# Sums of a factorization tower: two layers in one reduction, values stored one plane after another

## The diff under test

`zs`, the buffer from which the sums are taken, was 128 partitions x 128 rows x 8 values, with the 8 values of a row side by side. It becomes 16 planes of 128 rows each. Of layers 0 and 1 the two chunks of a pair no longer lie on different partitions: layer 0 takes partitions 0 to 63 and layer 1 partitions 64 to 127, with all 16 coordinates along the free dimension, and `take` writes them in two instructions of 64 partitions. One reduction over 16 planes then gives the sums of both layers, straight in the tower's input. Layer 2 keeps its form with 8 planes, a copy of one half and an add; the copy goes to the PSUM bank `stage`, and stands after the next group's `x0_out` in ScalarE's order. `w_sq_first` shares memory with `h1`.

```diff
-        zs = sb("zs", [P, P, 2 * DC])
-        zvec = sb("zvec", [P, 3, P])
-        zcross = sb("zcross", [P, 2, P])
+        zs = sb("zs", [P, 4 * DC, P])
+        zvec = sb("zvec", [P, P])
...
             def take(g, layer, p):
                 if layer == 2:
                     act.wait_ge(blocks_used, used[4 * g + 2 + p, 3])
-                if p == 0 and 3 * g + layer > 0:
-                    act.wait_ge(zvec_ready, 3 * g + layer)
+                    if p == 0:
+
+                        act.wait_ge(zvec_ready, 2 * g + 1)
+                    nc.scalar.activation(
+                        zs[:, DC * p:DC * (p + 1), 0:SIZES[g]],
+                        acc[:, BANK[layer][p], 0:cols(g)].rearrange("p (q b) -> p q b", q=DC), ACT.Relu,
+                    ).then_inc(taken, 1)
+                    return
+                if layer == 0 and p == 0 and g > 0:
+
+                    act.wait_ge(zvec_ready, 2 * g)
+                for c in range(2):
+                    first = DC * (2 * p + c)
+                    last = nc.scalar.activation(
+                        zs[H * layer:H * (layer + 1), first:first + DC, 0:SIZES[g]],
+                        acc[H * c:H * (c + 1), BANK[layer][p], 0:cols(g)].rearrange("p (q b) -> p q b", q=DC), ACT.Relu)
+                last.then_inc(taken, 1)
+
+            def cross(g):
+
+                if g + 2 < G:
+                    act.wait_ge(x0_in_sbuf, g + 3)
+                else:
+                    act.wait_ge(y_ready, g)
+                act.wait_ge(zvec_ready, 2 * g + 2)
                 nc.scalar.activation(
-                    zs[:, 0:SIZES[g], DC * p:DC * (p + 1)].rearrange("p b q -> p q b"),
-                    acc[:, BANK[layer][p], 0:cols(g)].rearrange("p (q b) -> p q b", q=DC), ACT.Relu,
-                ).then_inc(taken, 1)
-
-            def cross(g):
-                act.wait_ge(zvec_ready, 3 * g + 3)
-                if g > 0:
-                    act.wait_ge(mlp_in_ready, g)
-                for layer, first, tile in MLP_ROWS:
-                    other = H - first
-                    last = nc.scalar.activation(
-                        zcross[first:first + H, tile, 0:SIZES[g]], zvec[other:other + H, layer, 0:SIZES[g]], ACT.Copy)
-                last.then_inc(zcross_ready, 1)
+                    stage[0:H, 0:SIZES[g]], zvec[H:P, 0:SIZES[g]], ACT.Copy).then_inc(zcross_ready, 1)
...
                 xk_tiles(4 * g + 1)
-                if g > 0:
-                    cross(g - 1)
                 if g > 1:
                     y_out(g - 2)
                 take(g, 0, 0)
                 take(g, 0, 1)
                 if g + 1 < G:
                     x0_out(g + 1)
+                if g > 0:
+                    cross(g - 1)
...
-            def add_coordinates(g, layer):
-                dve.wait_ge(taken, 6 * g + 2 * layer + 2)
-                if layer == 0 and g > 0:
+            def add_first_layers(g):
+                dve.wait_ge(taken, 6 * g + 4)
+                if g > 0:
+                    dve.wait_ge(h1_done, g)
+                nc.vector.tensor_reduce(
+                    mlp_in[:, 0, 0:SIZES[g]], zs[:, :, 0:SIZES[g]].rearrange("p s b -> p b s"), AX.X, ALU.add).then_inc(zvec_ready, 1)
+
+            def add_last_layer(g):
+                dve.wait_ge(taken, 6 * g + 6)
+                if g > 0:
 
                     dve.wait_ge(mlp_in_ready, g)
-                nc.vector.tensor_reduce(zvec[:, layer, 0:SIZES[g]], zs[:, 0:SIZES[g]], AX.X, ALU.add).then_inc(zvec_ready, 1)
+                nc.vector.tensor_reduce(
+                    zvec[:, 0:SIZES[g]], zs[:, 0:2 * DC, 0:SIZES[g]].rearrange("p s b -> p b s"), AX.X, ALU.add).then_inc(zvec_ready, 1)
 
             def add_chunks(g):
+                dve.wait_ge(zvec_ready, 2 * g + 2)
                 dve.wait_ge(zcross_ready, g + 1)
-                if g > 0:
-                    dve.wait_ge(h1_done, g)
-                for layer, first, tile in MLP_ROWS:
-                    rows = slice(first, first + H)
-                    to = mlp_in[rows, tile if tile == 0 else 1 + g % 2, 0:SIZES[g]]
-                    last = nc.vector.tensor_tensor(
-                        to, zvec[rows, layer, 0:SIZES[g]], zcross[rows, tile, 0:SIZES[g]], ALU.add)
-                last.then_inc(mlp_in_ready, 1)
+                nc.vector.tensor_tensor(
+                    mlp_in[0:H, 1 + g % 2, 0:SIZES[g]], zvec[0:H, 0:SIZES[g]], stage[0:H, 0:SIZES[g]], ALU.add,
+                ).then_inc(mlp_in_ready, 1)
 
             def iteration(g):
                 if g > 0:
-                    add_coordinates(g - 1, 2)
+                    add_last_layer(g - 1)
...
-                add_coordinates(g, 0)
...
                     if j == 1:
-                        add_coordinates(g, 1)
+                        add_first_layers(g)
```

More of the change, by code:

```diff
@@ L44 @@
 BANK = [(0, 1), (2, 0), (1, 2)]
-MLP_ROWS = [(0, 0, 0), (1, H, 0), (2, 0, 1)]
 def build(nc, dense_t, ids, tables, w0_a, w0_b, w0_squares, w0_squares_first, w1, w2, wt1, bt1, wt2, bt2, wt3, out):
@@ L71, in build @@
         w_sq = sb("w_sq", [P, 2, H])
-        w_sq_first = sb("w_sq_first", [P, CHUNKS, H])
         w_cin = sb("w_cin", [P, 2, KT, H])
@@ L78, in build @@
         bt2_s = sb("bt2_s", [P, F2 // P])
-        zs = sb("zs", [P, P, 2 * DC])
-        zvec = sb("zvec", [P, 3, P])
-        zcross = sb("zcross", [P, 2, P])
+        zs = sb("zs", [P, 4 * DC, P])
+        zvec = sb("zvec", [P, P])
         mlp_in = sb("mlp_in", [P, 3, P])
         h1 = sb("h1", [P, F1 // P, P])
+        w_sq_first = h1[:, 0:2].rearrange("p i (c k) -> p (i c) k", k=H)
         h2 = sb("h2", [P, F2 // P, P])
@@ L734, in first_layer0, with add_chunks @@
                         ).then_inc(z_ready, 1)
-            def add_coordinates(g, layer):
-                dve.wait_ge(taken, 6 * g + 2 * layer + 2)
-                if layer == 0 and g > 0:
-                    dve.wait_ge(mlp_in_ready, g)
-                nc.vector.tensor_reduce(zvec[:, layer, 0:SIZES[g]], zs[:, 0:SIZES[g]], AX.X, ALU.add).then_inc(zvec_ready, 1)
-            def add_chunks(g):
-                dve.wait_ge(zcross_ready, g + 1)
+            def add_first_layers(g):
+                dve.wait_ge(taken, 6 * g + 4)
                 if g > 0:
                     dve.wait_ge(h1_done, g)
-                for layer, first, tile in MLP_ROWS:
-                    rows = slice(first, first + H)
-                    to = mlp_in[rows, tile if tile == 0 else 1 + g % 2, 0:SIZES[g]]
-                    last = nc.vector.tensor_tensor(
-                        to, zvec[rows, layer, 0:SIZES[g]], zcross[rows, tile, 0:SIZES[g]], ALU.add)
-                last.then_inc(mlp_in_ready, 1)
+                nc.vector.tensor_reduce(
[3 more added lines that the diff above has]
+                if g > 0:
+                    dve.wait_ge(mlp_in_ready, g)
+                nc.vector.tensor_reduce(
+                    zvec[:, 0:SIZES[g]], zs[:, 0:2 * DC, 0:SIZES[g]].rearrange("p s b -> p b s"), AX.X, ALU.add).then_inc(zvec_ready, 1)
+            def add_chunks(g):
+                dve.wait_ge(zvec_ready, 2 * g + 2)
+                dve.wait_ge(zcross_ready, g + 1)
+                nc.vector.tensor_tensor(
+                    mlp_in[0:H, 1 + g % 2, 0:SIZES[g]], zvec[0:H, 0:SIZES[g]], stage[0:H, 0:SIZES[g]], ALU.add,
+                ).then_inc(mlp_in_ready, 1)
             def iteration(g):
                 if g > 0:
-                    add_coordinates(g - 1, 2)
+                    add_last_layer(g - 1)
                 for j in range(4):
@@ L785, in _ @@
                 iteration(g)
-            add_coordinates(G - 1, 2)
+            add_last_layer(G - 1)
             add_chunks(G - 1)
```

## What the kernel has to compute

```python
e = stack([tbl_f[ids[:, f]] for f in range(32)], axis=1)        # (2048, 32, 16)
x0, xk, outs = e, e, []
for W in (W0, W1, W2):                                          # (32, 32 or 64, 64)
    xk = relu(einsum('bmd,bhd,mhk->bkd', x0, xk, W))            # (2048, 64, 16)
    outs.append(sum(xk, axis=2))                                # the sums over the coordinates
z = concatenate(outs, axis=1)                                   # (2048, 192)
h = concatenate([z, dense_ctx], axis=1)                         # (2048, 208)
h = maximum(h @ W_top1 + b_top1, 0)
h = maximum(h @ W_top2 + b_top2, 0)
y = h @ W_top3
```

## Baseline

| | us |
|---|---|
| time, median of 3 (lowest to highest) | 1205.94 (1204.53 to 1208.21) |
| the profiled execution's own time | 1202.48 |
| its span | 1200.7 |
| TensorE busy in the span | 1114.9 (93%) |
| VectorE busy | 1119.4 (93%) |
| ScalarE busy | 718.1 (60%) |
| GpSimd busy | 953.4 (79%) |
| products on VectorE, 477 instructions | 1039.1 |
| sums over coordinates on VectorE, 48 instructions | 57.7 |
| chain that ended last: TensorE / VectorE / issue | 56% / 29% / 10% |

### Its profile

How to read it: one execution, slowest core, us unless ns; L and a number is a source line. 1 busy time by engine, 2 the same in 40 slices (tenths; PEclk the granted TensorE clock), 3 DMA queues, 4 the chain that set the end, 5 groups by cost and what they waited for, 6 DMA issues and landing times.

```text
span 1200.7 us, 14707 instructions
## 1 busy us (share of the span) xinstructions
PE 1114.9 (93%) x5376; PEld 418.6 (35%) x5376; DVE 1119.4 (93%) x580; ACT 718.1 (60%) x1249; POOL 953.4 (79%) x626
## 2 busy tenths in 40 slices
PE   0179999999999999999999999999999999999997
PEld 0023333343333334333333433333343433334333
DVE  0189999999999999999999999999999999999993
ACT  0045575766657565665756666575667657566762
POOL 7778878888888988888898888889888888946511
PEclk9989999999999999999999999999999999999999
DMA  3366535254643626464462546446263644616200
GB/s 97 124 221 196 155 110 180 82 188 145 191 159 106 198 70 188 144 199 152 124 189 69 185 137 205 145 130 208 55 194 118 205 145 129 215 50 209 91 1 1
DMA packets 67026, 171.35 MB, mean 143 GB/s; under 512 B 14380, under 2 KB 23484, under 8 KB 66956
## 3 DMA queue, kind: packets, MB, share of 16 engines
q1 hardware_dynamic: 49244, 161.74, 38.2%
q0 software_dynamic: 16384, 4.23, 5.6%
q10 hardware_dynamic: 1328, 4.47, 0.9%
HBM read 161.98 MB, written 8.40 MB: 142 GB/s over the span
## 4 chain that ended last, share of the span: by engine, by line
PE 56%; DVE 29%; issue 10%; POOL 2%; ACT 2%; DMA 1%; DVEq 0%; SPq 0%; ACTq 0%
PE acc L470 44%; DVE z L712 27%; PE acc L429 6%; PE stage L494 3%; POOL looked_up L324 2%; DVE zvec L741 2%; PE stage L483 1%; PE acc L443 1%; ACT xk L574 1%; PE stage L484 1%; DMA x_b<-x_scratch 1%; DVE z L731 0%; DMA x_scratch<-x_t 0%; PE stage L400 0%; DMA looked_up<-tbl,idx 0%
## 5 line engine op out<-in xcount | busy, mean ns | idle before, releaser
L712 DVE TENSOR_TENSOR z<-x_b,xk 128x2048 f32<-128x2048 f32 (+1 forms) x477 | 1039.1, 2241 | 5.2 <-ACT xk L574 5.0
L470 PE MATMUL acc<-z,w_cin 128*64 128x512 f32 x3764 | 900.5, 597 | 21.7 <-DVE z L712 18.9
L324 POOL DMA_INDIRECT looked_up<-tbl,idx x512 | 489.2, 955 | 148.9 <-issue 144.4
L470 PEld LDWEIGHTS acc<-z,w_cin 128*64 128x64 f32 x3764 | 300.2, 138 | 588.8 <-issue 559.6
L580 ACT ACTIVATE xk<-acc 32x512 f32<-32x512 f32 x512 | 288.8, 564 | 76.5 <-DVE z L712 70.0
L340 POOL TENSOR_TENSOR zp<-x_b,rep 128x2048 f32<-128x2048 f32 x60 | 273.0, 4575 | 6.0 <-issue 2.3
L574 ACT ACTIVATE xk<-acc 64x512 f32<-64x512 f32 x256 | 145.9, 570 | 213.6 <-DVE z L712 119.8
L354 POOL TENSOR_TENSOR zp<-x_b,xk_pool 128x2048 f32<-128x2048 f32 (+1 forms) x48 | 191.0, 3979 | 66.2 <-ACT xk_pool L588 24.5
L597 ACT ACTIVATE zs<-acc 128x512 f32<-128x512 f32 x96 | 104.8, 1128 | 101.5 <-DVE zvec L741 74.4
L470 PE MATMUL acc<-zp,w_cin 128*64 128x512 f32 x332 | 150.3, 592 | 0.0
L588 ACT ACTIVATE xk_pool<-acc 32x512 f32<-32x512 f32 x192 | 113.3, 590 | 2.9
(11 more groups left out here) (27 smaller groups left out, 202.8 us busy)
## 6 DMA issues: line engine op xcount, KB each, us to landing
x_b<-x_scratch SPq DMA_DIRECT2D x248, 512.0 KB, 7.4
rep<-x_scratch SPq DMA_DIRECT2D x32, 512.0 KB, 12.0
looked_up<-tbl,idx POOLq DMA_INDIRECT x512, 2.4
x_scratch<-x_t SPq DMA_DIRECT2D x31, 256.0 KB, 2.4
x_b<-x_scratch ACTq DMA_DIRECT2D x8, 512.0 KB, 12.6
sq<-x_scratch SPq DMA_DIRECT2D x15, 256.0 KB
w_cin<-w SPq DMA_DIRECT2D x2, 512.0 KB, 4.8
wt_s<-wt SPq DMA_DIRECT2D x1, 512.0 KB, 6.5
```

What stands on the lines that cost most here:

```text
L324: pool.indirect_dma_start(out=looked_up[0:SIZES[g], g % 2, m * D:(m + 1) * D], out_offset=None, in_=tables[m], in_offset=bass.IndirectOffs ...
L470: last = nc.tensor.matmul(to[H * c:H * (c + 1)], w_cin[:, layer - 1, k], rows_of((s, j, c), u), start=(k == 0), stop=(k == KT - 1))
L712: nc.vector.tensor_tensor(block_at((s, j, c))[:, 0:last], of_chunk(x0_b[:, at, 0:last], s // 4, c), xk[:, 2 * arr + c, 0:n].unsqueeze(1).t ...
```

## Expected

VectorE was taken to bound the steady state, by little. Some 0.9 us a group over about 14 groups makes 12 us, plus about 1 us from the chain behind the last matmul: 1193 us, range 1189 to 1237.

## Measured

New time over old: 1.0063, so slower.

| | before | after |
|---|---|---|
| time, median of 5 runs (us) | 1206.99 (1204.53 to 1208.21) | 1214.69 (1213.0 to 1214.89) |
| ratio, 95% interval | | 1.0063 (1.0048 to 1.0078) |
| span of the profiled execution (us) | 1200.7 | 1212.8 |
| VectorE busy | 1119.4 | 1135.6 |
| ScalarE busy | 718.1 | 699.3 |

The account below looks back on a forecast made before the run.

Parts of the forecast that it names:

- The step that failed: VectorE's reductions: a pass of 2048 costs what such a product costs, 2.20 us; reductions fall from 3.39 to 3.33 us.
- The one pass for two layers and the single add: VectorE's reductions and adds in each group: together some 0.9 us saved, about 12 us over about 14 groups.
- TensorE's floor: Last full group: it takes 68.46 us, TensorE's floor, so VectorE's savings shorten a group by at most 1.13 us.
- The chain behind the last contraction: Behind the last matmul: the chain loses two copies and two adds, about 1 us.
- The added ScalarE instructions: ScalarE's takes: contiguous writes, twice the instructions for two layers, but ScalarE has idle time.
- the moved crossing copy: ScalarE's copy right after x0_out: waits for the next group's transposes, precedes VectorE's add, no new wait expected.
- The way to the other side: VectorE's scattered read, 512 bytes between neighbours: 2.8 us more a group, net 1.9, about 1237 us; slower chance 0.41.
- The saving on the adds: VectorE's three small adds in each group, 1.39 us, become one of about 0.5.

## Looking back

### Why the prediction was wrong

The prediction said that the kernel becomes faster, 1193 us; it took 1214.69.

- **The step that failed** is the assumption that a reduction of 2048 values costs what a product of 2048 values costs, 2.20 us from start to next start, and that the one of 1024 stays at 1.13. They took 3.64 and 1.84, 2.09 us a group more than the three reductions of before, where 0.06 less was forecast. The reason is the new layout of the buffer: each value that VectorE reads lies 512 bytes from the one before. This is the main cause of the slowdown: with the layout put back alone, and everything else of the change kept, the duration of the pass fell from 3.79 to 2.28 us and the kernel took 1194.2 us, 20.5 less than the changed one (13 groups alone: 917.18 and 898.04 us). The layout alone, put into the kernel before, made that one slower too: 1226.5 us against 1204.7.
- **The rest of the prediction held in kind, and its number in part by luck.** The one pass for two layers and the single add were foretold to end at 1193 us, and without the layout they end at 1194.2. But 0.9 us a group was foretold for them and a group became only 0.61 shorter (69.69 to 69.08). VectorE's own work fell further, to 68.45 us a group; the cap was TensorE. The prediction read TensorE's floor as 68.46 us from the last full group, where TensorE was busy for 67.98 us; over the 13 groups it was busy for 68.64. The last tower then ran 1.5 us shorter than in the kernel before, because TensorE's clock did not fall there, which was not foretold. The chain behind the last contraction lost about the 1 us that was forecast: TensorE's idle time before the last tower went from 3.86 to 2.64 us. The added ScalarE instructions and the moved crossing copy brought no wait of TensorE for ScalarE, as foretold.
- **The two halves add up.** The layout costs 21.7 us without the merged pass (1226.46 against 1204.73) and 20.5 with it; the merged pass and its single add give back 10.5 us in the old layout and 11.8 in the new one. The sum of this loss and this gain is about 10 us beside the 1204.73 of the kernel before, where 7.7 was measured beside 1206.99: a small loss, made of two larger terms.
- **The way to the other side was named, and its size was off.** The prediction gave a slower kernel a chance of 0.41 and priced VectorE's scattered read by ScalarE's scattered write, 0.92 ns a value more, or 2.8 us a group. The runs showed 0.71 ns a value and 2.09 us a group. The saving on the adds was put at 0.9 us a group together with the reductions' 0.06; the adds alone gave 1.24, because the one that is left, put at about 0.5, took 0.20 from start to next start, and the three of before took 1.44 on the mean. Of these 1.44 us some 0.63 were waiting that the prediction didn't see in its row: in 12 of 13 groups the first add ended just behind a GpSimd product, and with the layout alone, where none met such a product, the three took 0.81. So the net was 0.87 us more a group, not 1.9, and 13 groups made 11 us of it. The 1237 us named for this way don't follow from its own terms either: 14 groups of 1.9 us on 1205.94 make about 1233.
- **The engine that bounds was right.** VectorE was busy all through the steady state of both kernels, before and after the change (905.56 of 905.91 us, 917.18 of 917.18). TensorE's only long wait after the change, 18.1 us for a ReLU of the tower on ScalarE, was no cause: with that ReLU moved ahead the wait went and the time stayed, 1215.7 us.

### What to carry to other kernels

Before a buffer is turned around to make its writer faster, ask which of the two engines has idle time: here about 0.5 us was taken off each copy of 512 values on ScalarE, which was idle 40% of the span, and 0.71 ns a value was put on VectorE, which was never idle in the steady state. Keep the fast side's neighbours together for the engine that bounds; runs of four float32 were enough for VectorE. And when one engine has no idle time, look there first: a wait of another engine, however regular in the records, gave nothing when it was removed (18.1 us of waits gone, 1214.7 and 1215.7 us).

### What the runs showed of the hardware that was not expected

- VectorE reads runs of four float32 (16 bytes) with jumps of 2048 bytes between them as fast as a straight line (2277 ns for 2048 values in both), but pays 0.71 ns more for each value when every one lies 512 bytes from the last (3785 ns). Runs of two were not tried.
- ScalarE's writes of 512 values, contiguous 592 to 598 ns, took 1120 with 16 bytes between neighbours, 1128 with 32 and 1058 with 64: the step from contiguous to scattered counts, the distance hardly.
- A VectorE add with both inputs in SBUF, 0.27 us long by itself, took up to 1.71 us when it began inside a GpSimd product, and ended 0.15 or 0.16 us behind it in all 12 cases. It shows as a longer instruction, not as a wait. With one input in PSUM it took 0.27 us there (7 cases).
- Behind the last contraction TensorE's granted clock fell to 0.50, the lower of its two levels (1.2 GHz), in five of the six profiled kernels, and not at the same place. In the changed kernel it was 0.50 from 1204 to 1212 us, after TensorE had stood idle for 2.86 us before the last tower and had then done the tower's first layer; the second layer took 3.78 us there, and 2.05 in the kernel before and in the one with the layout put back. In the kernel before it fell one layer earlier (0.54 from 1190.7 to 1194.3 us, after 3.86 us of idleness), and the first layer took 3.54 us, against 2.28 in the changed kernel. With the layout put back it stayed at 1.00, after 2.64 us of idleness, and the first layer took 2.02. From its first to its last matmul the tower so took 9.0 us in the changed kernel, 8.1 in the kernel before and 6.6 with the layout put back; the matmuls are the same and so are the gaps between its layers (1.23 and 0.72 us), so these differences are the clock's. Why the clock fell at one place and not at another stays open.
